# TensorE multiplies the identity while it waits for late operands, in a two-layer decoder on eight cores

**Trace summary.** How to read it: one execution, slowest core, us unless ns; L and a number is a source line. 1 busy time by engine, 2 the same in 40 slices (tenths; PEclk the granted TensorE clock), 3 DMA queues, 4 the chain that set the end, 5 groups by cost and what they waited for, 6 DMA issues and landing times.

```text
span 211.9 us, 3908 instructions; the slowest of 8 cores (204.8 to 211.9 us)
## 1 busy us (share of the span) xinstructions
PE 165.8 (78%) x1300; PEld 133.2 (63%) x1300; DVE 132.9 (63%) x460; ACT 103.9 (49%) x317; POOL 57.1 (27%) x78
## 2 busy tenths in 40 slices
PE   0699979869668997947998999995519988629991
PEld 0377768655368997936876767765317666518990
DVE  0478998814874276452799897977154965344444
ACT  2156788740339321412788798995101655414220
POOL 8094690101101011017999940000040000020001
PEclk9999999967975796995899999998875999965899
DMA  5999960000000000000000000000000000000000
GB/s 142 293 298 344 321 248 5 3 0 3 0 0 2 3 0 0 3 0 2 0 0 3 0 3 0 0 0 5 0 0 0 2 3 0 3 0 0 0 3 14
DMA packets 1028, 9.02 MB, mean 43 GB/s; under 512 B 112, under 2 KB 240, under 8 KB 496
## 3 DMA queue, kind: packets, MB, share of 16 engines
q1 hardware_dynamic: 1008, 8.77, 13.1%
HBM read 8.70 MB, written 0.07 MB: 41 GB/s over the span
## 4 chain that ended last, share of the span: by engine, by line
PE 40%; DVE 27%; issue 17%; ACT 10%; DMA 3%; POOL 1%; POOLq 0%; DVEq 0%; ACTq 0%
PE PS L430 32%; DVE least L1035 6%; DVE PR L1063 5%; ACT PR L768 4%; PE PS L497 3%; DMA of_first<-in_first 3%; ACT PT L742 2%; DVE PR L1027 2%; PE PS L493 2%; ACT PR L758 2%; PE PS L435 1%; DVE PR L1053 1%; DVE QB L1165 1%; DVE acc L1216 1%; DVE x_mx L1168 1%
## 5 line engine op out<-in xcount | busy, mean ns | idle before, releaser
L430 PE MATMUL PS<-k_all,QB 128*128 128x256 f32 x192 | 50.7, 409 | 4.2 <-ACT PR L768 1.9
L430 PEld LDWEIGHTS PS<-k_all,QB 128*128 128x128 f32 x192 | 36.4, 204 | 13.8 <-issue 5.8
L768 ACT ACTIVATE PR<-PS,least 128x256 f32<-128x256 f32 x64 | 29.5, 472 | 10.7 <-DVE least L1035 10.3
L917 POOL TENSOR_TENSOR rstd<-ve,neghalf 128x1 f32<-128x1 f32 x9 | 5.0, 553 | 100.5 <-DVE ve L1107 100.5
L911 POOL TENSOR_SCALAR QB<-q_neg,of_first 128x256 f32<-128x256 f32 x30 | 27.5, 934 | 2.1 <-DVEq L1240 2.1
L742 ACT COPY PT<-PS 128x512 f32<-128x512 f32 (+1 forms) x40 | 22.4, 560 | 5.3 <-PE PS L497 3.7
L497 PE MATMUL PS<-of_second,PR 128*128 128x128 f32 x128 | 20.3, 284 | 4.9 <-DVE PR L1063 2.3
L1035 DVE TENSOR_REDUCE least<-PS 128x2 f32<-128x512 f32 x32 | 21.4, 670 | 3.4 <-PE PS L430 3.4
L497 PEld LDWEIGHTS PS<-of_second,PR 128*128 128x128 f32 x128 | 15.6, 144 | 9.9 <-issue 5.4
L758 ACT ACTIVATE PR<-PR,least 128x256 f32<-128x256 f32 x32 | 16.0, 501 | 9.5 <-DVE least L1027 9.4
L1063 DVE SCALAR_TENSOR_TENSOR PR<-PR,d_c 128x256 f32<-128x256 f32 x32 | 15.6, 530 | 0.6
(11 more groups left out here) (189 smaller groups left out, 273.7 us busy)
## 6 DMA issues: line engine op xcount, KB each, us to landing
of_sixth<-in_sixth SPq DMA_DIRECT2D x1, 3456.0 KB, 29.2
of_fourth<-in_fourth SPq DMA_DIRECT2D x1, 2056.0 KB, 16.4
of_fifth<-in_fifth SPq DMA_DIRECT2D x1, 1057.0 KB, 19.4
of_third<-in_third SPq DMA_DIRECT2D x1, 1025.0 KB, 9.3
of_first<-in_first SPq DMA_DIRECT2D x1, 586.0 KB, 5.7
of_second<-in_second SPq DMA_DIRECT2D x1, 320.0 KB, 6.6
out<-X SPq DMA_DIRECT2D x1, 64.0 KB, 1.6
```

The costliest lines, as they stand in the source:

```text
L430: return pe.matmul(o, l, r, start=start, stop=stop, skip_group_check=True)
L768: last = act.activation(PR[:, (2 * s + qt) % RING, j * T:(j + 1) * T], PS[:, i, j * T:(j + 1) * T], ACT.Exp, scale=-1.0, bias=least[:, s, ...
```

**Old kernel.**

| what | value |
|---|---|
| time, median of 3 runs | 212.39 us (212.18 to 213.33) |
| span of the profiled execution, slowest core | 211.9 us |
| spans of the 8 cores | 204.8 to 211.9 us |
| mean granted TensorE clock, core 2 (slowest) / core 1 (fastest) | 0.886 / 0.931 |
| PE (matmul) busy | 165.8 us, 78% |
| VectorE busy | 132.9 us, 63% |
| ScalarE busy | 103.9 us, 49% |
| GpSimd busy | 57.1 us, 27% |
| share of the chain that ended last: PE / VectorE / issue / ScalarE | 40% / 27% / 17% / 10% |

**Reference program.**

```python
x = _layernorm(x + _L0_attn_ref(x, ...))                 # 16 heads of 8, time bias      (a0)
x = _layernorm(x + _L0_xattn_ref(x, ctx_1024, ...))      # 64 keys of the context        (x0)
x = _layernorm(x + _L0_ffn_ref(x, router_w, w1, w2))     # 8 experts, gelu               (f0)
x = _layernorm(x + _L1_attn_ref(x, ...))                 # difference of two softmaxes   (d1)
x = _layernorm(x + _L1_xattn_ref(x, ctx_1024, ...))      # keys of context and of x      (x1)
x = _layernorm(x + _L1_ffn_ref(x, ...))                  # 8 experts and a shared, silu  (f1)
```

**Change tried.** A table gives for a step and a tile how many products of the 128 x 128 identity with itself TensorE makes into the bank that it has just taken, before it waits for the step's real operand. The step then overwrites the bank. For that the waits are moved behind `banks.take`. The table has sixteen entries with 85 products; the calls of `stay_busy` look up fourteen of them with 80 products (`values` and `d1_out` don't call it).

```diff
+BUSY = {("x0_turn", 0): 2, ("x0_turn", 1): 4, ("x0_query", 0): 2, ("x0_query", 1): 3, ("x0_back", 0): 5, ("x0_out", 0): 2,
+        ("x0_back", 1): 2, ("f0_turn", 0): 8, ("f0_turn", 1): 3, ("d1_turn", 1): 11, ("d1_scores", 0): 5,
+        ("d1_values", 3): 3, ("d1_out", 3): 2, ("x1_turn", 0): 18, ("x1_out", 0): 5, ("f1_turn", 0): 10}
...
-            def turn_tile(key, src, pool=REST):
+            def stay_busy(i, step, n):
+
+                for _ in range(BUSY.get((step, n), 0)):
+                    mm(PS[:, i, 0:P], ident, ident)
+
+            def turn_tile(key, src, step, n, sem_=None, value=0, pool=REST):
 
                 i = banks.take(pe, key, pool)
+                stay_busy(i, step, n)
+                if sem_ is not None:
+                    pe.wait_ge(sem_, value)
                 pe.transpose(PS[:, i, 0:P], src, ident).then_inc(banks.full[i], 1)
...
                     for qt in range(QT):
                         i = banks.take(pe, ("a", kind, s, qt), D1_SCORES)
+                        if qt == 0:
+                            stay_busy(i, "d1_scores", s)
+                            if s == 0:
+                                banks.await_read(pe, ("d1_k", 0))
+                                banks.await_read(pe, ("d1_k", 1))
+                            if masked_by_pool(kind, s):
+                                pe.wait_ge(masked_p, MASKED_P[(kind, s)])
+                            else:
+                                pe.wait_ge(masked, MASKED[(kind, s)])
...
             def x0_turn(q):
-                pe.wait_ge(x_new, X_NEW[("a0", q)])
-                turn_tile(("x0_x", q), X[:, q, :])
+                turn_tile(("x0_x", q), X[:, q, :], "x0_turn", q, x_new, X_NEW[("a0", q)])
 
             def x0_query(q):
+                i = banks.take(pe, ("x0_q", q), REST)
+                stay_busy(i, "x0_query", q)
                 banks.await_read(pe, ("x0_x", q))
-                i = banks.take(pe, ("x0_q", q), REST)
                 mm(PS[:, i, 0:P], V["x0_wq"], x0_xT[:, q, :]).then_inc(banks.full[i], 1)
...
             def x0_back(q):
-                banks.await_read(pe, ("x0_o", q))
-                turn_tile(("ot", "x0", q), on[:, q, :])
+                b, n = banks.place[("x0_o", q)]
+                turn_tile(("ot", "x0", q), on[:, q, :], "x0_back", q, banks.free[b], n + 1)
 
             def x0_out(q):
+                i = banks.take(pe, ("y", "x0", q), REST)
+                stay_busy(i, "x0_out", q)
                 banks.await_read(pe, ("ot", "x0", q))
-                i = banks.take(pe, ("y", "x0", q), REST)
                 mm(PS[:, i, 0:D], OT[:, q, :], V["x0_wo"]).then_inc(banks.full[i], 1)
```

More of the change, by code:

```diff
@@ L453, in scores @@
             def scores(kind, s):
-                if s == 0:
-                    for key in {"a0": ["a0_k"], "d1": [("d1_k", 0), ("d1_k", 1)], "x1": ["x1_k"]}[kind]:
-                        banks.await_read(pe, key)
+                if s == 0 and kind != "d1":
+                    banks.await_read(pe, {"a0": "a0_k", "x1": "x1_k"}[kind])
                 if kind == "d1":
[L459 to L462, removed]
                     for qt in range(QT):
                         i = banks.take(pe, ("a", kind, s, qt), D1_SCORES)
+                        if qt == 0:
[7 more added lines that the diff above has]
+                                pe.wait_ge(masked, MASKED[(kind, s)])
                         for j in range(2):
@@ L593, in x0_back @@
             def x0_back(q):
-                banks.await_read(pe, ("x0_o", q))
-                turn_tile(("ot", "x0", q), on[:, q, :])
+                b, n = banks.place[("x0_o", q)]
+                turn_tile(("ot", "x0", q), on[:, q, :], "x0_back", q, banks.free[b], n + 1)
             def x0_out(q):
+                i = banks.take(pe, ("y", "x0", q), REST)
+                stay_busy(i, "x0_out", q)
                 banks.await_read(pe, ("ot", "x0", q))
-                i = banks.take(pe, ("y", "x0", q), REST)
                 mm(PS[:, i, 0:D], OT[:, q, :], V["x0_wo"]).then_inc(banks.full[i], 1)
             def f0_turn(q):
-                pe.wait_ge(x_new, X_NEW[("x0", q)])
-                turn_tile(("f0_x", q), X[:, q, :])
+                turn_tile(("f0_x", q), X[:, q, :], "f0_turn", q, x_new, X_NEW[("x0", q)])
             def f0_logits(q):
@@ L630, in d1_turn @@
             def d1_turn(q):
-                pe.wait_ge(x_new, X_NEW[("f0", q)])
-                turn_tile(("d1_x", q), X[:, q, :])
+                turn_tile(("d1_x", q), X[:, q, :], "d1_turn", q, x_new, X_NEW[("f0", q)])
             def d1_project(q):
@@ L661, in x1_turn @@
             def x1_turn(q):
-                pe.wait_ge(x_new, X_NEW[("d1", q)])
-                turn_tile(("x1_x", q), X[:, q, :])
+                turn_tile(("x1_x", q), X[:, q, :], "x1_turn", q, x_new, X_NEW[("d1", q)])
             def x1_query():
@@ L694, in x1_out @@
             def x1_out():
-                pe.wait_ge(on_new, 1)
-                turn_tile(("ot", "x1", 0), on[:, 0, :])
+                turn_tile(("ot", "x1", 0), on[:, 0, :], "x1_out", 0, on_new, 1)
                 banks.await_read(pe, ("ot", "x1", 0))
@@ L701, in f1_turn @@
             def f1_turn():
-                pe.wait_ge(x_new, X_NEW[("x1", 0)])
-                turn_tile("f1_x", X[:, 0, :])
+                turn_tile("f1_x", X[:, 0, :], "f1_turn", 0, x_new, X_NEW[("x1", 0)])
             def f1_logits():
```

**Outcome.** New time over old: 0.961, so faster.

The kernel with the change takes 204.91 us (median of four runs, 204.71 to 205.56) against 212.39 us before. The recorded ratio is 0.961 with a 95% interval of 0.957 to 0.965; the two medians by themselves give 0.965. The profiled execution has a span of 203.3 us.

The account below looks back on a forecast made before the run. The prediction took TensorE at half clock to bound the kernel in the stage openings: 28 to 29 us there, at most about 14 us to win, three quarters taken as 10.4 us, giving 202.0 us, range 197.5 to 208.0.

Parts of the forecast that it names:

- TensorE waits between stages, its clock falls to 0.50, and the next opening runs at half rate: Stage openings after layer norm waits: granted clock 0.50, 6 records a microsecond instead of 12, PE full in both.
- The products fit into the waits and lengthen the chain by less than 1 us: Waits before normed tiles, x1 and elsewhere: 80 products, 13.3 us of TensorE at full clock, lengthen the chain under 1 us.
- The end of d1 stays as it was: End of d1: two table entries that no call reads leave it unchanged; no size given.
- At most 14 us, of which three quarters, 10.4 us, come: 202.0 us: Chain openings: 28 to 29 us at half clock, at most about 14 us to win, 10.4 us expected.
- The clock falls all the same, 215.5 us: Partly filled waits: clock still falls, products take 0.33 us each, about 3 us on the chain; chance of slower 0.06.

**Why the prediction was right, and which term was off.**

The main cause of the 3.9% is TensorE's clock in four stage openings. With the products, the products of f0, d1, x1 and f1 that follow a layer norm start at a granted clock of 1.00 instead of 0.50, and these openings became 1.81, 1.60, 1.80 and 1.77 us shorter in the mean of the eight cores. That is 6.98 us, where the mean core won 6.7 us in all. With the waits moved in the same way but no product made, the clock was 0.903 in the mean, the openings had nearly their old lengths, and the kernel took 212.94 us, against 214.08 us for the kernel before in the same session (ratio 0.9965, 0.991 to 1.002). With half of the products ahead of these openings, 22 of the 32 (four on each of eight cores) kept the gain, and the ten that didn't are those with a clock of 0.50 in them. The Trainium skill, in "TensorE: Matmul & The Clock Gate", section "What's actually happening", has it that "the default state is throttled, and activity releases the throttle"; the clocks of 0.903 without and 0.984 with the products agree with that.

Point by point:

- *TensorE waits between stages, its clock falls to 0.50, and the next opening runs at half rate.* The effect is right: 6 records a microsecond before, 11 after, PE full in both. But the fall doesn't always follow the wait for a layer norm. For d1 and, on most cores, x1 it came in that wait or right behind it. For f0 it came inside x0, on all eight cores before VectorE wrote x0's first normed tile, and for f1 on six of eight cores some 3 us or more before x1's tile. On core 2 the clock was 0.52 from 61 to 62 us, and the tile was written at 64.99 us. So products are needed inside x0 too: with the 20 made there left out, the stretch with f0's opening took 14.75 us in the mean, against 13.19 us with them.
- *The products fit into the waits and lengthen the chain by less than 1 us.* Right, but their price was set too low. At the full clock the 80 products (160 records) kept TensorE busy for 20.6 us on core 0, not 13.3, and the 18 ahead of x1 (36 records) took 4.18 us of the wait of 4.8 us, not 3.0: 8.6 records a microsecond instead of 12. They still fitted. The waits before normed tiles fell from 7.9 and 4.8 us to 0.7 us each on the profiled cores, and the two stretches of a0 and x0 with products became 0.75 us longer, what the clock did there included; between a0's two normed tiles, cores that kept the clock went from 9.7 to 9.95 us. It holds only while the clock is up: with the 20 products inside x0 left out, eight products ahead of f0 took 3.57 instead of 1.95 us on one core, and the transpose behind them came 2.66 us after its operand.
- *The end of d1 stays as it was.* Right: its clock is still 0.50 there (143 to 144 us, core 1).
- *At most 14 us, of which three quarters, 10.4 us, come: 202.0 us.* This is the step that was mis-sized; the time is 204.91 us, 7.5 us less than before (8.3 us by the ratio), and the mean core won 6.7 us. That it lies inside the range is owed in part to the range's width of 10.5 us. Two things were wrong in it.
  - The 14 us added the drops of the profiled core. About 2.9 us of it was a drop at the end of a0 that only this core had: its stretch there, from a0's first normed tile to the second, took 12.07 us, against 9.67 to 9.84 us on the other seven. No layer norm stands right before it: the clock fell at 44 us, between two waits of 0.95 and 1.04 us for ScalarE's copies (`PT`), and a0's second normed tile was written at 53.19 us. It isn't cured either: after the change three cores take 11.46 to 11.58 us there and five 9.94 to 9.96 us, and the profiled one has a clock of 0.50 at 47 us.
  - The four openings were counted at some 11.4 us (halves of 5.56, 5, 6.28 and 6 us), and gave 7.0, or 61% instead of three quarters; some 0.55 us of the 7.0 came with the moved waits alone. TensorE itself did get twice as fast, but other engines took its place: at f0 two table loads of 1.28 us and the gelu of ScalarE, which before had waited 0.69 and 1.11 us for TensorE, at x1 0.38 us of issue and 0.48 us of VectorE's copies. So a microsecond less at half clock was worth 0.20 us (39.3 to 6.5 us at half clock, 6.7 us won), not 0.5.
- *The clock falls all the same, 215.5 us.* It did not at these openings, but the price behind this rival is real where the clock is already down, as the 3.57 us show: 0.45 us for each of those eight products, where the prediction had 0.33.

The Trainium skill, in "TensorE: Matmul & The Clock Gate", section "HAM oscillation — how this bites in real kernels", puts the cost of throttled time at that time x (1 - 1.2/2.4). For the 32.8 us that went away, that is an estimate of 16.4 us. The measured 6.7 us differ, and the measurement decides: in this kernel ScalarE and VectorE bound parts of the openings once TensorE runs at the full clock.

What stays open is why the drop at the end of a0 comes on some cores and not on others, and what the two table entries that no call reads would do at the end of d1; neither was tried.

**What to carry to other kernels.**

Where the granted clock falls in a wait or ahead of it and PE is full at half clock right behind, throwaway products put into the waits pay, so long as they end before the operand arrives at the clock they actually get. Size the gain opening by opening, on several cores, up to the next engine that takes over, not as half of the throttled time of the slowest core. Places that look like pure cost (here the 20 products inside x0) can be what keeps the clock up for the next stage, so take a group out alone before dropping it.

**What the runs showed of the hardware.**

The same program on eight cores of one chip, each with its own rows, doesn't lose the clock at the same places: before, one core of eight dropped at the end of a0; after, three did. Half of the products ahead of f0 kept the full gain on all eight cores (13.04 to 13.06 us), half of those ahead of x1 on four of eight.
